# Node stages of a graph network rebuilt: gate products transposed, row sums on TensorE, steps overlapped

**Profiler page.** How to read it: one execution, slowest core, us unless ns; L and a number is a source line. 1 busy time by engine, 2 the same in 40 slices (tenths; PEclk the granted TensorE clock), 3 DMA queues, 4 the chain that set the end, 5 groups by cost and what they waited for, 6 DMA issues and landing times. The chain is left out here.

```text
span 10974.1 us, 147019 instructions
## 1 busy us (share of the span) xinstructions
PE 5804.8 (53%) x30636; PEld 5149.7 (47%) x30637; DVE 7960.1 (73%) x23145; ACT 2785.9 (25%) x9334; POOL 6855.7 (62%) x6962
## 2 busy tenths in 40 slices
PE   4444444448888788887644444444435344444441
PEld 4344444447777677776643333333334333333331
DVE  3787787778888888888766666666666666666666
ACT  0344334434444444444300111111110000000000
POOL 1777777766666666666400777777760577777772
PEclk7666666667777777777765555555556555555555
DMA  4787877862222222222300222222240222222223
GB/s 114 210 234 229 238 225 232 233 192 80 78 77 78 78 78 78 78 78 77 78 12 18 53 53 53 53 53 53 53 49 21 45 53 53 53 53 53 53 53 39
DMA packets 827643, 1011.22 MB, mean 92 GB/s; under 512 B 387306, under 2 KB 654150, under 8 KB 827129
## 3 DMA queue, kind: packets, MB, share of 16 engines
q0 software_dynamic: 276992, 682.58, 25.3%
q1 hardware_dynamic: 550087, 323.95, 10.2%
q10 hardware_dynamic: 434, 3.15, 0.1%
HBM read 756.59 MB, written 252.59 MB: 92 GB/s over the span
## 5 line engine op out<-in xcount | busy, mean ns | idle before, releaser
L1421 POOL DMA_INDIRECT c_g<-ltab,c_rec x3520 | 3341.6, 949 | 1986.2 <-issue 998.1
L1454 PE MATMUL c_psA<-c_g,c_hot 128*128 128x128 f32 x7040 | 1822.3, 441 | 2673.0 <-DVE c_hot L1499 2673.0
L1454 PEld LDWEIGHTS c_psA<-c_g,c_hot 128*128 128x128 f32 x7040 | 1567.6, 328 | 2927.8 <-DVE acc L1496 2860.8
L976 POOL DMA_INDIRECT a_g<-kvtab,a_row x1760 | 1837.4, 1044 | 1163.3 <-ACT a_row L984 722.4
L525 POOL DMA_INDIRECT acc<-kvtab,ks x1664 | 1670.5, 1004 | 506.8 <-issue 499.8
L1474 DVE SCALAR_TENSOR_TENSOR c_junk<-iota,c_rec,regA 128x128 f32<-128x128 f32 x3520 | 1031.3, 349 | 1044.0 <-DMA c_g<-ltab,c_rec 1043.8
L1496 DVE TENSOR_TENSOR acc<-acc,c_psA 128x128 f32 x3520 | 995.8, 283 | 543.8 <-issue 503.9
L1499 DVE TENSOR_SCALAR c_hot<-iota,c_rec,c_gate 128x128 f32<-128x128 f32 x3520 | 1225.0, 350 | 0.0
L1429 ACT COPY c_rec<-records 128x8 f32 (+1 forms) x880 | 173.1, 197 | 3975.9 <-DVE c_hot L1499 3964.2
L597 PE MATMUL e_psT<-ident,e_rec 128*96 128x128 f32 x1664 | 383.1, 392 | 953.5 <-ACT e_rec L548 953.5
L1007 ACT ACTIVATE a_wv<-a_g,a_wv 128x64 f32<-128x64 f32 x3520 | 881.3, 332 | 0.0
(11 more groups left out here) (212 smaller groups left out, 9112.5 us busy)
## 6 DMA issues: line engine op xcount, KB each, us to landing
kvtab<-acc SPq DMA_DIRECT2D x416, 512.0 KB
c_g<-ltab,c_rec POOLq DMA_INDIRECT x3520
e_rec<-in_edge_attr SPq DMA_DIRECT2D x103, 512.0 KB
a_g<-kvtab,a_row POOLq DMA_INDIRECT x1760
acc<-kvtab,ks POOLq DMA_INDIRECT x1664
ltab<-s_trow SPq DMA_DIRECT2D x28, 451.5 KB
kvtab<-n_kv SPq DMA_DIRECT2D x14, 899.5 KB
a_cut<-breaks SPq DMA_DIRECT2D x440, 4.0 KB
```

Source lines behind the costliest of these rows:

```text
L976: nc.gpsimd.indirect_dma_start(out=g[r][:, j, :], out_offset=None, in_=kvtab2, in_offset=bass.IndirectOffsetOnAxis(row[r][:, j:j + 1].bitc ...
L1421: nc.gpsimd.indirect_dma_start(out=g[r][:, j, :], out_offset=None, in_=ltab, in_offset=bass.IndirectOffsetOnAxis(rec[r][:, j, 0:1].bitcast ...
L1454: m = nc.tensor.matmul(psA[r][:, j * D:(j + 1) * D], hot[r % 2][:, j, :], g[r][:, j, 0:D], start=True, stop=True)
```

**Timings so far.**

| what | value |
|---|---|
| time, median of 3 runs | 10973.54 us |
| the profiled execution's own time, and its span | 10975.86 us, 10974.1 us |
| TensorE busy, weight loads | 5804.8 us, 5149.7 us |
| VectorE busy | 7960.1 us (73%) |
| ScalarE busy | 2785.9 us (25%) |
| GpSimd busy | 6855.7 us (62%) |
| granted TensorE clock, mean of the span | 0.618 of full speed |

**Reference program.**

```python
def _L0_gnn_ref(...):
    ...
    out = jax.ops.segment_sum(out_e.reshape(-1, HEADS * CH), dst, num_segments=N)
    out = out + x @ Wskip + bskip
    return out

def _L1_gnn_ref(x, row, col, ...):
    ...
    leaky = lambda v: jnp.where(v >= 0, v, 0.01 * v)
    h = x
    total = x
    for l in range(L):
        f1 = h[row]
        f2 = h[col]
        a1 = leaky(f1 @ nb_w[l] + nb_b[l])
        a2 = leaky(f2 @ self_w[l] + self_b[l])
        w = jnp.concatenate([a1, a2], axis=1) @ att_w[l] + att_b[l]
        mask = jax.nn.sigmoid(w[:, 0])
        support = h @ gcn_w[l]
        msg = mask[:, None] * support[col]
        out = jax.ops.segment_sum(msg, row, num_segments=N) + gcn_b[l]
        h = jax.nn.relu(out)
        total = total + h
    return total
...
x = _layernorm(x + _L0_gnn_ref(...), axis=-1)
x = _layernorm(x + _L1_gnn_ref(x, ...), axis=-1)
```

**Modification.** The three node stages are rebuilt. The steps are written out in place of a loop, with two buffers of h, of the gates and of the table rows, and TensorE and ScalarE work on the gates of one step while VectorE forms the h of the next. The gate products are made transposed (the weight is held, hT moves), so that their biases are one value per partition and ScalarE adds them; the sums over the features are products on TensorE, one with att_w spread over 128 columns, one with att_w as a single column. Squares and the copies of hT go to ScalarE, setting `acc` and doubling h to GpSimd. `acc` begins from the convolution's bias, and the bias addition behind the convolution goes. x is loaded in 14 chunks and `out` is stored in 14, each behind its step. Of the diff, the lines that are taken out stand in the kernel above.

```diff
     prepare = kind != "last"
+    normed = kind != "mid"
     W = [P, SB, D]
...
+    biases = sb("biases", [P, 2, D])
     if kind == "attn":
...
+        xT, wskip, den = sb("xT", W), sb("wskip", [P, D]), sb("den", [P, 2, SB, HEADS])
+    if normed:
+        r_, sq, st_ = sb("r", W), sb("sq", W), sb("stats", [P, 4, SB])
     if prepare:
+        h_ = [sb(f"h{k}", W) for k in range(2)]
         w = sb("w", [P, 3, D])
...
+        hT = sb("hT", [P, SB * D])
+        gate = [sb(f"gate{k}", [P, SB * D]) for k in range(2)]
+        trow = [sb(f"trow{k}", [P, SB, LR]) for k in range(2)]
+        cols = sb("cols", [P, 4])
+        att1_T = sb("att1_T", [P, D])
         attb = sb("attb", [P, 1])
...
     psT = st.enter_context(nc.psum_tensor(pre + "psT", [P, 1024], F32))
...
+    psK = st.enter_context(nc.psum_tensor(pre + "psK", [P, 1024], F32))
+    psU = st.enter_context(nc.psum_tensor(pre + "psU", [P, 1024], F32))
+    psW = st.enter_context(nc.psum_tensor(pre + "psW", [P, 1024], F32))
     def view(t):
         return t[:, 0:SB * D].rearrange("p (b d) -> p b d", d=D)
+    def bucket(t, j):
+        return t[:, j * D:(j + 1) * D]
     def row(k):
         return biases[:, k, :].unsqueeze(1).broadcast_to(W)
...
+    def span(i):
+        return slice(i * SB, (i + 1) * SB)
...
+    x_in = [sem(f"x_in{k}") for k in range(2)]
...
     block = st.enter_context(nc.Block())
...
+    SMALL = 16 * ((2 if kind == "attn" else 0) + (9 if prepare else 0))
     @block.sync
     def _(sp):
+        def put(dst, src, slow=False):
+            sp.dma_start(dst, src, allow_slow_non_contiguous=slow).then_inc(small, 16)
         def vec(dst, src):
...
+            put(dst, src.broadcast_to(list(dst.shape)))
+        def column(dst, src):
+            put(dst, src, True)
         if kind == "attn":
             sp.wait_ge(tail_zeroed, 1)
...
+            for i in range(NSTEP):
+                n = SB - (i == NSTEP - 1)
+                sp.dma_start(xall[:, i * SB:i * SB + n, :], a["x"][i * SB * P:(i * SB + n) * P, :].rearrange("(b p) d -> p b d", p=P)).then_inc(x_in[i % 2], 16)
+                if i == 0:
+                    put(wskip[:], a["L0_gnn_Wskip"])
+                    vec(biases[:, 0, :], a["L0_gnn_bskip"].rearrange("(o d) -> o d", o=1))
+                if n < SB:
+                    sp.dma_start(xall[0:REST, FULL, :], a["x"][FULL * P:N, :]).then_inc(x_in[i % 2], 16)
+                if i >= 1:
+                    sp.wait_ge(x_in[(i - 1) % 2], 16 * ((i - 1) // 2 + 1))
         if prepare:
             for k, n in enumerate(("nb", "self", "gcn")):
...
+                put(w[:, k, :], a[f"L1_gnn_{n}_w"][layer])
+            vec(biases[:, 1, :], a["L1_gnn_gcn_b"][layer:layer + 1, :])
+            column(cols[:, 0:1], a["L1_gnn_nb_b"][layer:layer + 1, :].rearrange("o d -> d o"))
+            column(cols[:, 1:2], a["L1_gnn_self_b"][layer:layer + 1, :].rearrange("o d -> d o"))
+            column(cols[:, 2:3], a["L1_gnn_att_w"][layer, 0:D, :])
+            column(cols[:, 3:4], a["L1_gnn_att_w"][layer, D:2 * D, :])
             vec(attb[:], a["L1_gnn_att_b"][layer:layer + 1, :])
             lt = ltab[layer].rearrange("(b p) d -> p b d", p=P)
...
+            for i in range(NSTEP):
+                sp.wait_ge(support_read, i + 1)
+                sp.wait_ge(s_read, i + 1)
+                sp.dma_start(lt[:, span(i), :], trow[i % 2][:]).then_inc(stored[i % 2], 16)
+            for k in range(2):
+                sp.wait_ge(stored[k], 16 * (NSTEP // 2))
         else:
...
+            for i in range(NSTEP):
+                n = SB - (i == NSTEP - 1)
+                sp.wait_ge(h_ready, i + 1)
+                sp.dma_start(out[i * SB * P:(i * SB + n) * P, :].rearrange("(b p) d -> p b d", p=P), xall[:, i * SB:i * SB + n, :]).then_inc(stored[0], 16)
+            sp.dma_start(out[FULL * P:N, :], xall[0:REST, FULL, :]).then_inc(stored[0], 16)
+            sp.wait_ge(stored[0], 16 * NSTEP + 16)
     @block.gpsimd
     def _(pool):
         if kind == "attn":
             nc.gpsimd.memset(xall[:, FULL, :], 0.0).then_inc(tail_zeroed, 1)
...
+        if not prepare:
+            return
+        pool.wait_ge(small, SMALL)
+        for i in range(NSTEP):
+            pool.wait_ge(out_ready if kind == "attn" else h_ready, i + 1)
+            nc.gpsimd.tensor_copy(acc[:, span(i), 0:D], row(1)).then_inc(acc_set, 1)
+            if kind == "attn":
+                pool.wait_ge(h_ready, i + 1)
+                pool.wait_ge(x_biased, i + 1)
+                pool.wait_ge(x_turned, i + 1)
+                nc.gpsimd.tensor_tensor(xall[:, span(i), :], h_[i % 2][:], h_[i % 2][:], ALU.add).then_inc(doubled, 1)
+        pool.wait_ge(acc_set, NSTEP)
+        if kind == "attn":
+            pool.wait_ge(doubled, NSTEP)
     @block.scalar
     def _(act):
...
         def turn(i):
...
+            if prepare and i > 0:
+                p = i - 1
+                act.wait_ge(h_turned, p + 1)
+                wait_used(act, support_ready, p)
+                nc.scalar.copy(hT[:], psT[:, 0:SB * D]).then_inc(hT_ready, 1)
+                act.wait_ge(product_ready, 2 * p + 1)
+                wait_used(act, s_ready, p)
+                nc.scalar.activation(gate[0][:], psU[:, 0:SB * D], ACT.Identity, bias=cols[:, 0:1]).then_inc(biased, 1)
+            if kind == "attn" and i + 1 < NSTEP:
+                act.wait_ge(x_turned, i + 2)
+                act.wait_ge(skip_ready, i + 1)
+                nc.scalar.copy(xT[:], view(psT)).then_inc(xT_ready, 1)
+            if normed and i < NSTEP:
+                act.wait_ge(centred, i + 1)
+                nc.scalar.activation(sq[:], r_[:], ACT.Square).then_inc(squared, 1)
+            if prepare and i > 0:
+                p = i - 1
+                act.wait_ge(support_ready, p + 1)
+                if p >= 2:
+                    act.wait_ge(stored[p % 2], 16 * (p // 2))
+                nc.scalar.copy(trow[p % 2][:, :, 0:D], view(psW)).then_inc(support_read, 1)
+                act.wait_ge(product_ready, 2 * p + 2)
+                nc.scalar.activation(gate[1][:], psU[:, 0:SB * D], ACT.Identity, bias=cols[:, 1:2]).then_inc(biased, 1)
+            if normed and i < NSTEP:
                 act.wait_ge(var_ready, i + 1)
                 nc.scalar.activation(st_[:, 3, :], st_[:, 2, :], ACT.Sqrt, bias=c["eps"][:, 0:1], scale=1.0 / D).then_inc(sd_ready, 1)
...
+            if prepare and i > 0:
+                p = i - 1
+                act.wait_ge(s_ready, p + 1)
+                nc.scalar.copy(s1_all[:, span(p), :], view(psW))
+                nc.scalar.activation(trow[p % 2][:, :, D], psW[:, SB * D:SB * D + SB], ACT.Identity, bias=attb[:, 0:1]).then_inc(s_read, 1)
+        if not prepare:
+            for i in range(NSTEP):
+                turn(i)
+            return
+        act.wait_ge(small, SMALL)
+        if kind == "attn":
+            act.wait_ge(x_turned, 1)
+            nc.scalar.copy(xT[:], view(psT)).then_inc(xT_ready, 1)
+        for i in range(NSTEP + 1):
+            turn(i)
     @block.tensor
     def _(pe):
         if not prepare:
             return
+        def turn_x(i):
+            pe.wait_ge(x_in[i % 2], 16 * (i // 2 + 1) + (16 if i == NSTEP - 1 else 0))
+            wait_used(pe, hT_ready, i - 1)
+            for j in range(SB):
+                m = nc.tensor.transpose(bucket(psT, j), xall[:, i * SB + j, :], c["ident"][:])
+            m.then_inc(x_turned, 1)
+        def skip(i):
+            pe.wait_ge(xT_ready, i + 1)
+            wait_used(pe, r_ready, i)
+            for j in range(SB):
+                m = nc.tensor.matmul(bucket(psK, j), xT[:, j, :], wskip[:], start=True, stop=True)
+            m.then_inc(skip_ready, 1)
+        def gate_product(i, k):
+            if k == 0:
+                wait_used(pe, biased, 2 * i)
+            else:
+                pe.wait_ge(biased, 2 * i + 1)
+            for lo in (0, 512):
+                hi = min(lo + 512, SB * D)
+                m = nc.tensor.matmul(psU[:, lo:hi], w[:, k, :], hT[:, lo:hi], start=True, stop=True)
+            m.then_inc(product_ready, 1)
+        def support(i):
+            wait_used(pe, s_read, i)
+            for j in range(SB):
+                m = nc.tensor.matmul(bucket(psW, j), bucket(hT, j), w[:, 2, :], start=True, stop=True)
+            m.then_inc(support_ready, 1)
+        def scores(i):
+            pe.wait_ge(leaked, 2 * i + 1)
+            pe.wait_ge(support_read, i + 1)
+            for lo in (0, 512):
+                hi = min(lo + 512, SB * D)
+                nc.tensor.matmul(psW[:, lo:hi], att1_T[:], gate[0][:, lo:hi], start=True, stop=True)
+            pe.wait_ge(leaked, 2 * i + 2)
+            for j in range(SB):
+                m = nc.tensor.matmul(psW[:, SB * D + j:SB * D + j + 1], bucket(gate[1], j), cols[:, 3:4], start=True, stop=True)
+            m.then_inc(s_ready, 1)
+        def turn(i):
+            p = i - 1
+            if i > 0:
+                pe.wait_ge(h_ready, p + 1)
```

(171 more changed lines are left out.)

11 lines of the change are left out of this document (removed).

**Forecast.** The prediction took TensorE to bound the attention and middle steps after the change, and gathers the convolutions. Savings of 250 + 120 + 42 = 412 us gave 10560 us, with a range of 10470 to 10660 in 8 of 10.

**Outcome.** Run time went down by 3.9%.

The kernel after takes 10547.82 us (median of 4 runs, 10544.26 to 10551.08) against 10973.28 us (4 runs, 10968.78 to 10974.89): a ratio of 0.9613, 95% interval 0.9596 to 0.9629.

| stretch | before, us | after, us | difference |
|---|---|---|---|
| start to the first clearing of the attention node stage | 5443.8 | 5465.1 | +21.3 |
| attention node stage, to the first gather of convolution 1 | 557.1 | 250.3 | -306.8 |
| convolution 1, to the first pass over `acc` of the middle stage | 2248.6 | 2266.1 | +17.5 |
| middle node stage, to the first gather of convolution 2 | 318.2 | 201.4 | -116.8 |
| convolution 2, to the first pass over `acc` of the last stage | 2248.5 | 2258.9 | +10.4 |

The account below looks back on a forecast made before the run.

Parts of the forecast that it names:

- a term that it put at nothing: Convolutions between the node stages: bound by gathers, they were claimed to keep their time, so no change was counted.
- Attention stage, forecast 250 us saved: Attention node stage: 527 us were to become about 280, with a step of about 17 us bounded by TensorE.
- the 15.1 us of the forecast: TensorE's work in an attention step: 11.2 us for 35 product blocks, 2.4 for 14 transposes, 1.5 for seven column sums.
- the 30 us for start and drain: Attention stage: start and drain were to add 30 us to the stage after the change.
- The weights behind fourteen chunks of x: Start of the attention stage: the weights queue behind fourteen chunks of x and come about 13 us later.
- Middle stage, forecast 120 us: Middle node stage: VectorE falls to 4 us, TensorE needs about 13.5 us; 14 steps down from 22.2 us save 120 us.
- The forecast's reading of the step before: Middle stage before: a step of about 22.2 us, taking 4 us as what precedes the clearing of acc.
- Last stage, forecast 42 us: Last node stage: 23 us from steps of about 8.2 us, 14 us from the final store, 5 us from the bias load.
- The convolutions between, bound by gathers, keep their time: Convolutions between the node stages: claimed to keep their time because gathers bound them.
- The way to slower, GpSimd passes of 25 us each: GpSimd's two new attention passes at 25 us each: steps of 50 us, middle 25 us, end about 11150 us; slower 0.02.

**Why the prediction was right, and which step of it failed.**

The forecast was 10560 us with a range of 10470 to 10660, and 10547.82 us was measured. The main cause is that the node steps, nearly serial before, became short and overlapped: the three node stages together fell from 1033.3 to 559.2 us by the traces. In the attention stage, where most of it lies, a step fell from 37.6 to 13.8 us; VectorE was busy 23.9 us of it before and 12.5 us after, and its idle time fell from 13.7 to 1.3 us. The forecast saved 412 us in its terms; these gave 479 us, and a term that it put at nothing took 54 us back. That the total came within 13 us is luck: the errors nearly cancelled.

- Attention stage, forecast 250 us saved: the trace shows 306.8 us (557.1 to 250.3). The mechanism was as forecast, two sizes were not. The step was put at 17 us, bound by TensorE with 0.32 us per block of product (128 nodes by one weight); it is 13.8 us in the mean, since a block took 0.247 us (1.73 us for seven) where the granted clock was 1.00 (0.94 over the whole stage). Before, a block took 0.375 us at a granted clock of 0.61. In steps at full clock TensorE's groups add up to 12.24 us and not to the 15.1 us of the forecast. That is 13 x 3.2 = 42 us of the error. The rest is mostly the 30 us for start and drain, which the forecast charged to the kernel after and not to the one before: start, last step and drain together took 68.4 us before (557.1 - 488.7) and 71.3 us after (250.3 - 179.0).
- VectorE is nearly as full as TensorE there: with two bias additions and the square given back to it, the step rose to 16.4 us.
- Of the 306.8 us, the overlap of one step's gates with the next step's layer norm is 105.7 us: with VectorE made to wait for the gates before the next step, the stage took 356.0 us and the step 22.1 us. That includes a granted clock of 0.78 instead of 0.94. The other 201 us come from the rest of the rebuilding, shorter passes, a shorter chain within a step and the higher clock; the runs do not divide that part.
- The weights behind fourteen chunks of x, forecast as 13 us of later start: the first VectorE pass came 35.1 us into the stage (5465.1 to 5500.2) against 24.5 us before (5443.8 to 5468.3), so 10.6 us. Right, within 2.4 us.
- Middle stage, forecast 120 us: 116.8 us, with a step that settles at 13.65 us (forecast 13.5). Right, and for its reason as far as tried: VectorE does not bound it, since two more VectorE passes a step, taken from ScalarE, left it at 13.65 us, and TensorE was busy 129.6 of 150 us (granted clock 0.75). The forecast's reading of the step before was a little off: what precedes the clearing of `acc` in a step is 2.8 us (8249.46 to 8252.26) and not 4, which puts that step at 22.3 us instead of 22.2.
- Last stage, forecast 42 us with 5 us for the bias load at its start: 50.5 us without that load, and 4.8 us for the load. The steps fell by 9.82 - 7.39 = 2.4 us (forecast 1.6) and the tail behind the final normalization from 21 to 4.1 us (forecast 14 us off it).
- "The convolutions between, bound by gathers, keep their time": this step failed. Each of GpSimd's gathers became 11 ns longer (944 to 955 ns in the convolutions, 946 to 957 ns in edge pass and attention), and the stretches outside the node stages grew by 49 us, 54 us without the bias load's gain. With the doubling of h and the setting of `acc` taken back from GpSimd to VectorE, the gathers fell back to 944 to 946 ns, the profiled span became 45 us shorter, and the kernel took 10500.72 us. The kernel before, profiled on the same chip, kept its 945 to 947 ns. So GpSimd's node work causes the 11 ns; how it does so stays open.
- The way to slower, GpSimd passes of 25 us each: the doubling took 1.68 us and the setting of `acc` 0.93 to 1.87 us. The work did cost time, but in the gathers of other stages: with it given back to VectorE, the attention step stayed at 13.8 us.

**What to carry to other kernels.**

Where steps are serial, sum the busy time per step of each engine after the change and take the largest as the floor; when two engines come out within a microsecond of each other, a pass moved between them moves the step. Size TensorE's share with a block time from a stretch with the load that is to come, not from the idle stretch before, and charge start and drain to both kernels or to neither. And when work goes to an engine that bounds other stages, look at those stages too: here two short GpSimd passes a step cost 45 us, all of it in stages that they are not part of.

**What the runs showed of the hardware.**

GpSimd's gathers took 944 to 947 ns (medians) in the four kernels in which GpSimd did little else in the node stages, the kernel before among them, and 955 to 957 ns in the three in which it set `acc` (28 copies) and doubled h (14 additions), with their waits, from the first gather of the program on. 112 clearings of one column, or two copies and two additions of one column, did not do it. The cause is not known.

An fp32 VectorE addition with two SBUF inputs of 128 x 896 took 1.03 us alone and 2.24 us while GpSimd added a tile of that size. In one attention step of the kernel after, GpSimd's addition runs from 5570.04 to 5571.72 us and VectorE's pass from 5570.43 to 5572.67: the pass ends 0.95 us behind the addition, nearly the whole 1.03 us, so it hardly advanced while the two overlapped. In the middle stage GpSimd's copy into `acc` and a VectorE addition of two SBUF inputs start within 0.03 us of each other (8050.95 and 8050.98 us); there VectorE kept its 1.09 us and the copy took 1.86 us, against 0.93 us in the attention step. The Trainium skill, GPSIMD Engine Reference, section Specifications, says that GpSimd shares its SBUF interfaces with VectorE and contends with VectorE instructions that have two SBUF inputs; the 2.24 us agree. The Trainium skill, GPSIMD Engine Reference, section Key points, puts VectorE at about twice GpSimd's speed in elementwise work; here the doubling of h took 1.68 us on GpSimd, as an addition, and 0.63 us on VectorE, as a product with a constant, a factor of 2.7, while addition against addition (1.68 and 1.03 us) gives 1.6.

A relu that reads straight from `acc`, whose buckets are 130 elements apart, took 1.08 us on VectorE, also with GpSimd idle, where the kernel before took 0.63 us for one from a dense tile. The pitch alone does not do it: a VectorE copy of a row, repeated into seven buckets of `acc`, took 0.68 us. What makes the difference was not tried.
